# A two-pass matrix chain in fp32 with Winograd-type products: the first pair's preparation reordered, the first late strip load and its transposition moved

## The edit

On ScalarE the rounded operands of the first pair are made in the order 0, 3, 2, 1, all before the last panel of z; on VectorE the rests are made in the order 0, 3, 1, 2, and the waits that count them are adapted by two lookups. VectorE's work for products 4 to 6, the fourth sum of the first pair and the first sum of the second pair are set in a new order. The first `turn` of the second stage (strip 26) moves from behind product 3 to behind product 5 (the sixth), and the strip's load moves behind the loads of the second pair's four quarters. All other pairs keep their order.

```diff
--- before.py
+++ after.py
@@ -361,6 +361,15 @@
                 return a12_lo_first
             return side_r[i % 2]["a11_lo" if name == "a11" else name]
 
+        FIRST_HIGH = [0, 3, 2, 1]
+        FIRST_LOWS = [0, 3, 1, 2]
+
+        def nth_high(j):
+            return FIRST_HIGH.index(j) if j < RING else j
+
+        def nth_low(j):
+            return max(FIRST_LOWS.index(m) for m in range(j + 1)) if j < RING else j
+
         def raw_of(j):
             i, (name, _) = j // 7, PRODUCTS[j % 7]
             return side_f[i % 2][name]
@@ -456,7 +465,6 @@
             load_side(0, "a12")
             load_x(0)
             sp.wait_ge(s_mm, len(REST))
-            load_strips(LATE)
             for i in range(PAIRS):
                 if i + 1 < PAIRS:
                     for e in range(2):
@@ -464,6 +472,8 @@
                             sp.wait_ge(s_kept[e], 16 * (2 * i + 4))
                     for name in ("a21", "a22", "a11", "a12"):
                         load_side(i + 1, name)
+                if i == 0:
+                    load_strips(LATE)
                 if i >= 1:
                     for r in range(2):
                         store_out(i - 1, r)
@@ -718,7 +728,7 @@
                 j, (_, b) = 7 * i + s, PRODUCTS[s]
                 acc = (acc_x[i % 2], acc_y, acc_x[i % 2], acc_z, acc_x[i % 2], acc_z, acc_x[i % 2])[s]
                 seen = (7 * (i - 1), 7 * (i - 1) + 2, 7 * i + 1, 7 * (i - 1) + 6, 7 * i + 3, 7 * i + 4, 7 * i + 5)[s]
-                pe.wait_ge(s_lo2, j + 1)
+                pe.wait_ge(s_lo2, nth_low(j) + 1)
                 if seen > 0:
                     pe.wait_ge(s_c, seen)
                 hi, lo = ring[j % RING], low_of(j)
@@ -893,13 +903,13 @@
                 keep_some(HALVES[n] - 1)
             z_after(len(REST) - 2)
             side_high(0)
+            side_high(3)
+            side_high(2)
             side_high(1)
             act.wait_ge(s_mm, len(REST))
             z_made(HK - 1, NB - 1 - G, z_bot, s_zb)
             act.wait_ge(s_zb, HK)
             z_high(HK - 1, B21, 2, blocks(z_bot, 2))
-            side_high(2)
-            side_high(3)
             act.wait_ge(s_zd, 4 * HK)
             z_high(HK - 1, T2, 3, z_part(HK - 1, T2, 3, 1, False))
             for j in range(RING, LAST):
@@ -1105,7 +1115,7 @@
 
             def side_low(j):
                 if j < LAST:
-                    dve.wait_ge(s_hi2, j + 1)
+                    dve.wait_ge(s_hi2, nth_high(j) + 1)
                     if j % 7 == 0 and j >= 14:
                         dve.wait_ge(s_mm2, j - 13)
                     nc.vector.tensor_tensor(low_of(j), raw_of(j), ring[j % RING], ALU.subtract).then_inc(s_lo2, 1)
@@ -1148,30 +1158,38 @@
             dve.wait_ge(s_u8, 1)
             side_low(0)
             side_sum(0, 1)
+            side_low(3)
+            side_sum(0, 2)
             dve.wait_ge(s_mm, len(REST))
             side_low(1)
+            side_low(2)
             dve.wait_ge(s_zh, 4 * HK - 1)
             z_low(HK - 1, B21, 2, blocks(z_bot, 2))
-            side_sum(0, 2)
-            side_low(2)
             add_product(0, 0)
+            side_sum(0, 3)
             dve.wait_ge(s_zh, 4 * HK)
             z_low(HK - 1, T2, 3, z_part(HK - 1, T2, 3, 1, False))
-            side_low(3)
-            side_sum(0, 3)
             add_product(0, 1)
+            side_low(4)
+            side_low(5)
             add_product(0, 2)
+            side_low(6)
+            add_product(0, 3)
+            side_sum(1, 0)
             for i in range(PAIRS):
                 for s in range(7):
-                    if 7 * i + s >= 3:
+                    if 7 * i + s >= 4:
                         add_product(i, s)
-                    if s == 3 and turns:
+                    if s == 3 and i > 0 and turns:
                         turn_some(1)
-                    if 1 <= s <= 4 and i + 1 < PAIRS:
+                    if i == 0 and s == 5:
+                        turn_some(1)
+                    if 1 <= s <= 4 and i + 1 < PAIRS and (i, s) != (0, 1):
                         side_sum(i + 1, s - 1)
                     if s >= 5:
                         statistics(2 * i + s - 5)
-                    side_low(7 * i + s + RING)
+                    if 7 * i + s >= 3:
+                        side_low(7 * i + s + RING)
                     if i == PAIRS - 1 and s >= 5:
                         normalise(2 * i + s - 5)
```

## What the kernel has to compute

```python
def _layernorm(x, axis=-1, eps=1e-05):
    m = jnp.mean(x, axis=axis, keepdims=True)
    v = jnp.var(x, axis=axis, keepdims=True)
    return (x - m) / jnp.sqrt(v + eps)

def reference(x, adj):          # x 2048x512, adj 2048x2048, fp32
    def _L0_gnn_ref(x, Coefficient2, A):
        def adjacent_mat(adj):
            adj = adj + jnp.eye(adj.shape[0], dtype=adj.dtype)
            deg = jnp.sum(adj, axis=1)
            dinv = jnp.where(deg > 0, deg ** (-0.5), 0.0).astype(adj.dtype)
            return dinv[:, None] * adj * dinv[None, :]
        A_c = jax.lax.stop_gradient(A)
        adj = adjacent_mat((A_c + A_c.T) * 0.5)
        y = Coefficient2 @ adj
        y = y @ x
        return y
    return _layernorm(x + _L0_gnn_ref(x, adj, adj), axis=-1)
```

## Baseline

| what | before |
|---|---|
| time, median of 3 runs | 395.65 us (395.25 to 396.04) |
| the profiled execution's own time | 395.25 us |
| its span | 393.5 us |
| granted TensorE clock, share of full speed | 0.996 |
| PE busy / DVE busy / ACT busy / POOL busy | 379.3 / 314.0 / 171.7 / 120.3 us |
| one matmul of the second stage, 128x256 (L572) | 283 ns of its own, overlapping the next |
| `side_high`, 128x1024 (ACT L846) | 1059 ns mean |
| `side_low`, 128x1024 (DVE L1111) | 1218 to 1228 ns mean |
| transposition of one half strip (DVE L1016) | 1081 ns mean, two for each `turn` |
| `add_product` (DVE L1124) | 419 ns mean |
| a quarter's load, 4 DMAs of 128 KB, each from issue to landing | 3.3 us median |

### One profiled run, no edit

How to read it: one execution, slowest core, us unless ns; L and a number is a source line. 1 busy time by engine, 2 the same in 40 slices (tenths; PEclk the granted TensorE clock), 3 DMA queues, 4 the chain that set the end, 5 groups by cost and what they waited for, 6 DMA issues and landing times.

```text
span 393.5 us, 6771 instructions
## 1 busy us (share of the span) xinstructions
PE 379.3 (96%) x2457; PEld 342.5 (87%) x2457; DVE 314.0 (80%) x514; ACT 171.7 (44%) x254; POOL 120.3 (31%) x162
## 2 busy tenths in 40 slices
PE   7999999999999999999999997999999999999994
PEld 6777887888888888888888896999999999999994
DVE  1777879887764889986874799998989898989744
ACT  1655445533325355534324433545463636354620
POOL 1155655632214334523114210404040404040301
PEclk9999999999999999999999999999999999999998
DMA  7999875467373886778878594868696868664001
GB/s 221 343 345 346 237 203 178 141 203 243 111 213 108 255 278 216 220 251 263 261 232 215 154 234 150 220 208 214 204 225 197 213 203 214 196 182 140 28 27 55
DMA packets 69010, 80.15 MB, mean 204 GB/s; under 512 B 6257, under 2 KB 55281, under 8 KB 68977
## 3 DMA queue, kind: packets, MB, share of 16 engines
q1 hardware_dynamic: 65664, 67.66, 59.4%
q10 hardware_dynamic: 3312, 12.06, 8.8%
HBM read 58.72 MB, written 20.97 MB: 203 GB/s over the span
## 4 chain that ended last, share of the span: by engine, by line
PE 87%; DVE 6%; issue 3%; DMA 2%; ACT 1%; SPq 1%; POOLq 0%; POOL 0%; DVEq 0%; ACTq 0%
PE ps L572 26%; PE ps L574 26%; PE ps L573 26%; PE ps L608 4%; PE ps L616 3%; DMA store<-adj 1%; PE ps L578 1%; DVE s L1104 1%; DMA a<-turned_rows 1%; DVE s_r L1111 1%; ACT ring L846 1%; DVE lots_s L920 1%; PE ps L589 1%; DVE turned_late L1016 1%; PE ps L599 0%
## 5 line engine op out<-in xcount | busy, mean ns | idle before, releaser
L572 PE MATMUL ps<-store_lo,ring 128*128 128x256 f32 x328 | 93.0, 283 | 2.1 <-DVE xy L1124 2.1
L573 PE MATMUL ps<-store_lo,ring 128*128 128x256 f32 x328 | 92.8, 283 | 0.0
L572 PE MATMUL ps<-u_hi,w_hi 128*128 128x512 f32 x176 | 69.7, 396 | 0.0
L573 PE MATMUL ps<-u_lo,w_hi 128*128 128x512 f32 x176 | 68.5, 389 | 0.0
L574 PE MATMUL ps<-u_hi,store_lo 128*128 128x512 f32 x176 | 68.5, 389 | 0.0
L572 PEld LDWEIGHTS ps<-store_lo,ring 128*128 128x128 f32 x328 | 62.9, 192 | 2.5 <-DVE a_lo_r L1111 1.6
L573 PEld LDWEIGHTS ps<-store_lo,ring 128*128 128x128 f32 x328 | 63.0, 192 | 0.0
L1016 DVE STREAM_TRANSPOSE turned<-strips 128x512 f32<-128x512 f32 x52 | 52.1, 1081 | 12.6 <-DMA strips<-adj 12.6
L846 ACT ACTIVATE ring<-a 128x1024 fp32r<-128x1024 f32 x32 | 33.9, 1059 | 44.5 <-PE ps L574 31.3
L559 POOL TENSOR_SCALAR minus_mean<-mean_var 128x1 f32<-128x1 f32 x14 | 15.5, 1108 | 109.0 <-DVE mean_var L1134 109.0
L574 PE MATMUL ps<-store_lo,s_r 128*128 128x256 f32 x152 | 43.0, 283 | 0.0
(11 more groups left out here) (129 smaller groups left out, 823.8 us busy)
## 6 DMA issues: line engine op xcount, KB each, us to landing
a<-turned_rows SPq DMA_DIRECT2D x128, 128.0 KB, 3.3
strips<-adj SPq DMA_DIRECT2D x104, 128.0 KB, 3.5
turned_rows<-turned ACTq DMA_DIRECT2D x23, 512.0 KB, 3.4
u_x<-x SPq DMA_DIRECT2D x16, 256.0 KB, 4.3
xy<-x SPq DMA_DIRECT2D x16, 256.0 KB, 2.9
out<-xy SPq DMA_DIRECT2D x16, 256.0 KB, 3.6
lots_s<-adj SPq DMA_DIRECT2D x13, 256.0 KB, 4.2
strips_late<-adj SPq DMA_DIRECT2D x24, 128.0 KB, 3.3
```

Source lines behind the costliest of these rows:

```text
L572: nc.tensor.matmul(out_, hi, mov_hi, start=first, stop=False, skip_group_check=onto)
L573: nc.tensor.matmul(out_, hi, mov_lo, start=False, stop=False, skip_group_check=onto)
```

## Timing with the edit

Run time stayed within half a per cent, up by 0.48%.

| | before | with the change |
|---|---|---|
| time, median of 12 runs each | 395.80 us (395.25 to 396.52) | 397.49 us (396.55 to 399.45) |
| ratio | | 1.0048, 95% interval 1.0034 to 1.0063 |
| profiled execution's own time, span | 395.25, 393.5 us | 398.76, 396.9 us |
| granted TensorE clock, mean | 0.996 | 0.989 |

The kernel became slower: by 1.7 us between the medians, by about 1.9 us by the ratio. The profiled execution lies near the upper end of the runs: its span is 3.4 us longer. The mean granted clock of the twelve executions ran from 0.988 to 0.998. The three with 0.988 or 0.989 took 398.20 to 399.45 us, the two with 0.998 took 396.55 and 397.12 us.

What follows compares the result with a forecast made beforehand. TensorE was taken as the second stage's bound, 2.87 us a product. Minus 4.1, plus 0.7, 2.6 and 1.5 was given as about plus 0.6 us: 396.2 us predicted, range 393.6 to 397.6.

Steps and rivals of the forecast that it cites:

- the three waits of the first pair: First pair, second stage: TensorE's waits before products 2, 5 and 6 (0.9, 1.7, 1.5 us) would go, 4.1 us in all.
- product 9 would lose 0.7 us to the moved turn: Second pair: product 9 would lose 0.7 us because the turn of strip 26 now comes behind product 5.
- the turn would end at 243.9 us and the quarters stand behind it in the queue: SyncE's queue: the turn would end at about 243.9 us, before 241.2; store, next strip's issues and third pair's quarters follow.
- a21 and a22 would be landed at 254.4 us and product 11 lose 2.6 us: Third pair's quarters, wanted at 250.1, would land about 254.4 us; VectorE idles about 4 us, product 11 waits 2.6 us.
- product 13 would lose 1.5 us to a late add: Behind product 11: the next turn would delay the add before product 13 by 1.5 us.
- The other side: Third pair: a22 lands in time or VectorE's lead absorbs its wait; only 0.7 us lost, about 392.3 us; faster had 0.30.

## Afterwards

### Why the kernel became slower, and where the prediction went wrong

The main cause: moving the turn of strip 26 from behind product 3 to behind product 5 held up SyncE's queue, in which the third pair's quarters stand behind that strip's store and the next strip's loads. The queue stood until 244.4 us instead of 241.2, the quarters were asked for at 249.0 instead of 244.2 us, VectorE idled 5.7 us before the third pair's first sum, and product 11 waited 4.1 us for the add behind that sum. Three runs show it: the turn moved alone made the kernel before slower, 399.17 us against 395.36 (ratio 1.010); the reordering of ScalarE and VectorE alone made it faster, 393.77 us against 395.26 (0.996); and the whole change with nothing but the quarters put ahead of the store and the strip in SyncE's queue took 392.77 us against 395.36 (0.994). That the quarters could not have come earlier, or that VectorE's new order leaves too little lead, is ruled out by the last one.

The Trainium skill, "DMA: Bandwidth & Descriptors", section "Anatomy of one DMA — SWDGE (gpsimd) path", says that DMA engines don't wait on semaphores, and that such a wait happens on the issuing sequencer before dispatch. The section is on the path of GpSimd; the trace of these issues by SyncE agrees: while the store's wait was pending the DMA share was 0.00 from 240 to 244 us.

The forecast was slower by about 0.6 us, 396.2 us (its terms, minus 4.1, plus 0.7, 2.6 and 1.5, add up to 0.7). Measured were 397.49 us, slower by 1.7 to 1.9 us. That is inside the range that was given, 0.1 us below its upper end, and partly for a reason that the range did not count with, the clock. The mechanism was right, the queue behind the moved turn; two terms were too small. Term by term, in the profiled execution, counted from the start of product 0 and against the kernel before:

- That the three waits of the first pair (4.1 us in all) would go: right. Product 6 started at 239.9 us where 239.5 was forecast, 4.0 us earlier than before; 0.3 us of a wait stayed before it.
- That product 9 would lose 0.7 us to the moved turn: it lost 0.4 us.
- That the turn would end at 243.9 us and the quarters stand behind it in the queue: right as a mechanism, the turn ended at 244.4.
- That a21 and a22 would be landed at 254.4 us and product 11 lose 2.6 us: this is the step that failed, by size. a22's last load landed at 256.3 us, and product 11 lost 4.3 us. Strip 27's four loads took 4.17 us to issue instead of 2.6, one of them 2.17 us, which nothing in the trace explains; with the turn's 0.5 us the quarters were asked for 2.1 us later than the forecast's steps give (246.9 us), and that is the whole error: the eight issues took 4.0 us, about as forecast, and the loads landed 3.3 us after their issue (median), as forecast. In the run with the gap filled by 32 transpositions on TensorE the four issues took 2.60 us, the sum still started 0.7 us later than forecast, and product 11 lost 3.4 us. So a slow issue is a part of the error and not all of it.
- That product 13 would lose 1.5 us to a late add: between product 11 and product 14 it was 2.6 us, and not as a wait. Left out was the clock. In and behind the gap the granted clock was 0.50 for 6.8 us, 1.2 instead of 2.4 GHz. The add for product 13 ended at 266.06 us, and the product started at 267.47; with TensorE at full speed it could have started about 1.2 us earlier, an estimate from these two times. With the clock kept up, in the run with the gap filled, product 13 waited 0.85 us for its add.

Minus 4.0, plus 0.4, 4.3 and 2.6 make the 3.3 us by which product 14 was late in this execution. It is one of the longer ones. The mean granted clock tells the executions apart: a stretch of 6.8 us at half speed lowers it by 0.009, so the two executions with 0.998 can't have had one. They took 396.55 and 397.12 us, 1.0 us over the median before on average; the three with 0.988 or 0.989 took 3.0 us more than that median. So about 1 us of loss is there without the slow stretch (two executions only), and about 2 us more come with the slow stretch in the longest ones; whether the clock alone makes these 2 us, or the quarters are later still in the same executions, isn't shown. The run with the gap filled, whose five executions had 0.997 to 1.000, had the same ratio as the change (1.0049 against 1.0048). How the loss of the median is divided between later quarters and the clock stays open.

The other side was named too: with a22 in time only small losses would stay, 392.3 us. That is nearly what the kernel with the quarters first in the queue did, 392.77 us, 2.6 us under the kernel before where 3.4 were forecast.

A table of the distance from the start of product 0 to that of product 14, the stretch in which all the waits above lie:

| kernel | distance | against before | ratio of the times |
|---|---|---|---|
| before | 44.64 us | | |
| the change | 47.97 us | +3.33 | 1.0048 |
| the change, gap filled | 45.68 us | +1.04 | 1.0049 |
| the turn moved alone | 47.75 us | +3.11 | 1.0101 |
| the change, turn back | 43.86 us | -0.78 | 0.9969 |
| the reordering alone | 42.77 us | -1.87 | 0.9962 |
| the change, store and strip issued by ScalarE | 43.41 us | -1.23 | 0.9996 |
| the change, quarters first in the queue | 42.39 us | -2.25 | 0.9936 |

The distances are those of one profiled execution each, the ratios those of all runs; they agree in their order only roughly (1 us is 0.25%): the start of product 0 itself lay between 222.07 and 223.04 us in these profiles, and executions of one of these kernels differ by up to 3 us.

### What to carry to other kernels

When work is moved on a compute engine, look for the queue whose next entry waits for it, and list what stands behind that entry: here a transposition that VectorE could well make later held up loads that had nothing to do with it. In a queue that issues in order, put an entry that waits for a compute engine behind those that could go already. A lead won early in a stage is only worth what the next transfer allows: compute when each load would be wanted at the new pace, and when it can be there.

### What the runs showed of the hardware

- The granted clock fell to 0.50 in a wait of 4.13 us (at 258.0 us; TensorE worked again from 259.1), behind one of 2.95 us, and in one profile, with the turn back behind product 3, behind a wait of only 1.83 us (0.64 in the window from 242 to 246 us). Waits of 1.55 and 1.39 us in the kernel before, one of 2.24 us with the reordering alone, and one of 2.03 us with the store and the strip issued by ScalarE left it at 1.00. Behind the 2.95 us wait it fell only after TensorE had taken up its work again: 0.89 from 260 to 262 us, 0.50 from 262 to 264. So the length of a wait alone didn't decide it.
- With 32 fp32 transpositions of 128x128, 3.66 us together, in place of this idleness the granted clock was 1.00 throughout the second stage up to the end of product 14, and the five executions had means of 0.997 to 1.000.
- Five DMA issues on ScalarE, four of them 3.13 us together, delayed its next activation until 248.1 us and so a product by 2.0 us. The Trainium skill, "DMA: Bandwidth & Descriptors", section "Issuing engines are not separate DMA queues", says that issuing from several engines saves only the sequencer's time, usually small beside the transfer; here the four loads took 3.13 us to issue and landed 5.7 to 7.6 us after their issue, so the first is not small beside the second, and it was ScalarE's time that was short.
- One DMA issue of 128 KB took 2.17 us on SyncE (at 246.77 us with the change), where its neighbours took 0.4 to 0.66. What held it isn't seen in the trace, and no run tests it.
